# Batch 2's attention turned by VectorE and transfers, its energies in batch 0's mixing

## What was changed

Batch 2's attention is no longer turned by TensorE; VectorE turns it into `attn`, and 16 transfers, in two halves of eight, place it in a new tile `steps`. Its energies move from batch 1's mixing to batch 0's, ahead of `mix(0, 3)`, and batch 3's energies stay in batch 1's mixing. ScalarE's exponentials and normalisation of batch 2 move ahead of its copies of batch 1's turned attention. PSUM banks are assigned anew; the second gate half-block of the feed-forward stage waits for 14 of the 16 additions to x instead of 16. Batch 3's transfers are in two halves with xT(3)'s load between them. x(3)'s load, `down_s`, columns and thirds 9 and 10 have new places in SyncE's list, and thirds 3, 8 and 9 are rounded at other places. Input x of batch 2 is laid out by blocks as batch 3's was.

```diff
 
-        last_attn = ctxT[:, LT:2 * LT, :]
+
+        steps = sb("steps", [P, NT * H], F32)
+        attn_at = [attn, attn, steps[:].rearrange("p (n h) -> p n h", n=NT), ctxT[:, LT:2 * LT, :]]
...
         hT_hi, hT_lo = [[h[:, m, :, :] for h in halves] for m in range(2)]
 
 
-        turned_attn = hT[:, 0, :].rearrange("p (j t c) -> p j t c", t=LT, c=32)
-        last_attnT = hT[:, 1, :].rearrange("p (i k n) -> p i k n", i=4, k=NT)
+        attn_blocks = [attn[:].rearrange("p a (j t c) -> p (a j) t c", t=LT, c=32),
+                       hT[:, 0, :].rearrange("p (j t c) -> p j t c", t=LT, c=32)]
+
+        placed = [steps[:].rearrange("p (i k n) -> p i k n", i=4, k=NT),
+                  hT[:, 1, :].rearrange("p (i k n) -> p i k n", i=4, k=NT)]
 
         silu = attn[:, 0:2, :]
         fused = attn[:, 2:4, :]
-        f_hi = sb("f_hi", [P, 2, L], F16)
-        f_lo = sb("f_lo", [P, 2, L], F16)
-
...
         c_bank = bank[6:8]
         e_bank = bank[4:6] + bank[0:2]
 
-        t_bank = [e_bank, e_bank, [bank[6], bank[7], bank[2], bank[6]]]
-
-        mix_bank = [[bank[2], bank[3], bank[2], bank[3]]] * 2 + [[bank[7], bank[3], bank[2], bank[6]]] * 2
+        t_bank = [e_bank, [bank[6], bank[7], bank[2], bank[6]]]
+
+        mix_bank = [[bank[i] for i in order] for order in ([2, 3, 2, 3], [3, 2, 3, 2], [6, 7, 3, 2], [6, 7, 3, 2])]
         acc_bank = bank[0:4]
         gu_bank = [bank[4:6], bank[6:8]]
...
                                      turned[32 * i:32 * (i + 1), 4 * g:4 * (g + 1), :, :].rearrange("p k t c -> p (k t c)")
                                      ).then_inc(hT_landed[b], 16)
 
-            def place_attn():
-
-                sp.wait_ge(attn_turned, NT)
-                for i in range(4):
+            def place_attn(b, half):
+
+                sp.wait_ge(attn_turned, (b - 1) * NT)
+                for i in range(2 * half, 2 * half + 2):
                     for g in range(4):
-                        sp.dma_start(last_attnT[32 * g:32 * (g + 1), i, :, :].rearrange("p k n -> p (k n)"),
-                                     turned_attn[32 * i:32 * (i + 1), 4 * g:4 * (g + 1), :, :].rearrange("p k t c -> p (k t c)")
-                                     ).then_inc(last_landed, 16)
+                        sp.dma_start(placed[b - 2][32 * g:32 * (g + 1), i, :, :].rearrange("p k n -> p (k n)"),
+                                     attn_blocks[b - 2][32 * i:32 * (i + 1), 4 * g:4 * (g + 1), :, :].rearrange("p k t c -> p (k t c)")
+                                     ).then_inc(attn_landed[b - 2], 16)
 
             def load_column(c):
 
...
             load_column(2)
             load_weights(8)
             load_x(3)
-            load_column(3)
             sp.dma_start(down_s[:], down_scale.rearrange("(a h) -> a h", a=1).broadcast_to([P, H])
                          ).then_inc(down_s_landed, 16)
+            place_attn(2, 0)
+            load_column(3)
+            place_attn(2, 1)
             load_weights(9)
+            load_weights(10)
             load_column(4)
-            load_weights(10)
             load_weights(11)
             load_column(5)
-            place_attn()
+            place_attn(3, 0)
             load_xT(3)
+            place_attn(3, 1)
             load_weights(12)
             place_rows(0)
             for t in range(13, 3 * NJ):
...
                 nc.vector.scalar_tensor_tensor(xr, mix_bank[b][l][:], ln_scale[:, b, l:l + 1], xr,
                                                ALU.mult, ALU.add).then_inc(x1_done, 1)
 
-            def turn_attn():
+            def turn_attn(b):
+                if b == 2:
+
+                    dve.wait_ge(attnT_filled, 2 * NT)
                 for n in range(NT):
-                    dve.wait_ge(attn_done, (NB - 1) * NT + n + 1)
-                    nc.vector.transpose(turned_attn[:, :, n, :], last_attn[:, n, :].rearrange("p (j c) -> p j c", c=32)
+                    dve.wait_ge(attn_done, b * NT + n + 1)
+                    nc.vector.transpose(attn_blocks[b - 2][:, :, n, :], attn_at[b][:, n, :].rearrange("p (j c) -> p j c", c=32)
                                         ).then_inc(attn_turned, 1)
 
             def turn_rows(b):
 
 
                 if b == 0:
-                    dve.wait_ge(attn_turned, NT)
+                    dve.wait_ge(attn_turned, 2 * NT)
                 for l in range(LT):
                     dve.wait_ge(norm_done, b * LT + l + 1)
                     nc.vector.transpose(turned[:, :, l, :], norm[:, l, :].rearrange("p (j c) -> p j c", c=32)
...
             x_parts(1)
             x_statistics(1)
             x1_rows(0, 2)
-
-            x1_rows(0, 3)
-            magic_numbers(5)
-            round_weights(3)
-            x1_rows(1, 0)
             for n in range(NT):
                 energy_max(2, n)
+            magic_numbers(5)
+            x1_rows(0, 3)
+            for n in range(NT):
+                invert_sum(2, n)
+            add_magic(3)
+            turn_attn(2)
+            x1_rows(1, 0)
+            subtract_magic(3)
             magic_numbers(6)
             for l in range(3):
                 h_parts(0, l)
-            for n in range(NT):
-                invert_sum(2, n)
             round_weights(4)
+            x1_rows(1, 1)
             magic_numbers(7)
-            x1_rows(1, 1)
             last = NB - 1
             for n in range(NT):
...
             for n in range(NT):
                 invert_sum(last, n)
             x1_rows(1, 2)
-            turn_attn()
+            turn_attn(last)
             x1_rows(1, 3)
             round_weights(6)
             x_parts(2)
             x_statistics(2)
+            magic_numbers(8)
             x1_rows(2, 0)
             turn_rows(0)
             x1_rows(2, 1)
             x_parts(last)
             x_statistics(last)
             x1_rows(2, 2)
-            magic_numbers(8)
             round_weights(7)
             x1_rows(2, 3)
             bound_products()
             magic_numbers(9)
             x1_rows(last, 0)
             scale_products()
-            add_magic(9)
-            magic_numbers(10)
             for k in range(KT):
                 copy_hT_lo(0, k)
+            magic_numbers(10)
             x1_rows(last, 1)
             x1_rows(last, 2)
             dve.wait_ge(down_s_landed, 16)
             nc.vector.tensor_scalar_mul(down_s[:], down_s[:], -0.5 / W_SHIFT).then_inc(down_s_done, 1)
-            subtract_magic(9)
             x1_rows(last, 3)
+            round_weights(9)
             magic_numbers(11)
 
             def fuse_up(b, j, q):
...
                 normalise(1, n)
             copy_qk(2, 1)
             square_column(0)
-            square_column(1)
-
+
+            for n in range(NT):
+                exponentials(2, n)
+            for n in range(NT):
+                normalise(2, n)
             for k in range(NT):
                 copy_attnT(1, k)
             shift_weights(4)
             shift_weights(5)
-            square_column(2)
-            for n in range(NT):
-                exponentials(2, n)
+            square_column(1)
             copy_qk(3, 0)
             copy_qk(3, 1)
-            for n in range(NT):
-                normalise(2, n)
+            square_column(2)
             shift_weights(6)
-            square_column(3)
 
             for n in range(NT):
                 exponentials(3, n)
             for n in range(NT):
                 normalise(3, n)
-            for k in range(NT):
-                copy_attnT(2, k)
+            square_column(3)
             for l in range(LT):
                 layernorm(0, l)
             shift_weights(7)
             square_column(4)
+            shift_weights(8)
             square_column(5)
-            shift_weights(8)
             shift_weights(9)
             for k in range(KT):
                 copy_hT_hi(0, k)
...
             def energies(b):
                 pe.wait_ge(qk_done, b * 2 + 2)
                 for n in range(NT):
-                    if b == NB - 1:
+                    if b == 1:
+
+                        pe.wait_ge(attnT_done, n + 1)
+                    elif b:
 
                         pe.wait_ge(exp_done, (b - 1) * NT + (n + 1))
-                    elif b:
-
-                        pe.wait_ge(attnT_done, (b - 1) * NT + (n + 1))
                     mm(e_bank[n][:], qT[:, b % 2, n * P:(n + 1) * P], kT[:, b % 2, :], start=True, stop=True
                        ).then_inc(energy_filled, 1)
 
...
                 if b == 0:
                     pe.wait_ge(consts_done, 3)
                 pe.wait_ge(attn_done, b * NT + NT)
-                if b == 2:
-
-                    pe.wait_ge(qk_done, 2 * NB)
-                    pe.wait_ge(x1_done, LT + 3)
+                if b == 1:
+
+                    pe.wait_ge(qk_done, 6)
+                    pe.wait_ge(x1_done, 3)
                 for k in range(NT):
-                    if b == 2 and k == 3:
-                        pe.wait_ge(attnT_done, b * NT + 1)
```

(101 more changed lines are left out.)

## The program it belongs to

```python
def attention(x_normed, ctx):                       # 4 batches; x 512x512, ctx 512x256
    query = einsum('bnc,dc->bnd', ctx, Wq) + bq     # d = 128
    key   = einsum('bnc,dc->bnd', ctx, Wk) + bk
    att   = softmax(einsum('bnd,bmd->bnm', query, key), -1)
    return einsum('bln,bmn->blm', x_normed, att)
x = x + attention(layernorm(x), ctx)
h = layernorm(x)
g = silu((h @ fp8(gate_w)) * gate_scale) * ((h @ fp8(up_w)) * up_scale)   # 512 -> 1536
x = x + (g @ fp8(down_w)) * down_scale                                    # 1536 -> 512
```

## The kernel as it stood

| | |
|---|---|
| median of three runs | 349.8 us (349.2 to 350.08) |
| the profiled execution's own time | 349.75 us |
| its span | 348.0 us |
| TensorE matmul busy | 340.3 us, 98% |
| VectorE, ScalarE, GpSimd busy | 221.6, 176.5, 132.7 us |
| granted TensorE clock, mean | 0.999 of full speed |
| first matmul of the feed-forward stage | 94.12 us from the span's start |
| first `down` matmul | 102.11 us |

### Its profile

The page is one execution under the profiler, slowest core; times in us unless marked ns, Lnnn a source line. Parts: engine busy times, 40 slices in busy tenths (PEclk is TensorE's granted clock), DMA queues, the critical chain, the costliest instruction groups (busy, mean ns, idle before and its releaser), DMA issues.

```text
span 348.0 us, 4274 instructions
## 1 busy us (share of the span) xinstructions
PE 340.3 (98%) x1386; PEld 157.9 (45%) x1409; DVE 221.6 (64%) x346; ACT 176.5 (51%) x266; POOL 132.7 (38%) x94
## 2 busy tenths in 40 slices
PE   8999999999999999999999999999999999999995
PEld 6454544543444444444444444444444444444442
DVE  0699888989988788866546536744662453243246
ACT  2578769742656763733567454545823423422230
POOL 1066624019400100025059825624994029980001
PEclk9999999999999999999999999999999999999999
DMA  7999799357324001200000220000013001520003
GB/s 262 426 417 410 265 390 368 110 160 215 121 60 123 0 0 49 72 0 0 0 0 1 53 68 3 0 0 0 0 37 83 0 2 75 197 90 0 2 0 121
DMA packets 12493, 36.35 MB, mean 104 GB/s; under 512 B 2368, under 2 KB 2624, under 8 KB 10688
## 3 DMA queue, kind: packets, MB, share of 16 engines
q1 hardware_dynamic: 12192, 35.80, 29.6%
q10 hardware_dynamic: 288, 0.39, 0.3%
HBM read 26.75 MB, written 4.19 MB: 89 GB/s over the span
## 4 chain that ended last, share of the span: by engine, by line
PE 87%; DVE 10%; issue 2%; POOL 0%; DVEq 0%
PE bank L1063 23%; PE bank L1064 23%; PE bank L1073 12%; PE bank L1072 10%; PE bank L1012 8%; PE bank L963 4%; PE bank L976 4%; DVE x_all L501 1%; DVE part L427 1%; PE bank L1020 1%; PE bank L991 1%; DVE attnT L744 1%; DVE attnT L739 1%; DVE raw L466 1%; DVE ctxT L517 1%
## 5 line engine op out<-in xcount | busy, mean ns | idle before, releaser
L656 DVE SCALAR_TENSOR_TENSOR attn<-bank,scales,attn 128x512 f32<-128x512 f32 x48 | 36.0, 749 | 72.7 <-PE bank L1064 70.2
L1063 PE MATMUL bank<-hT,gate_q 128*128 128x512 f16 x192 | 72.8, 379 | 0.7 <-DVE x_all L501 0.7
L1064 PE MATMUL bank<-hT,gate_q 128*128 128x512 f16 x192 | 72.8, 379 | 0.0
L1063 PE MATMUL bank<-hT,up_q 128*128 128x512 f16 x192 | 72.8, 379 | 0.0
L1064 PE MATMUL bank<-hT,up_q 128*128 128x512 f16 x192 | 72.8, 379 | 0.0
L902 ACT ACTIVATE f_hi<-attn 128x512 f16<-128x512 f32 x46 | 29.0, 630 | 83.0 <-DVE attn L656 83.0
L1073 PE MATMUL bank<-down_q,f_lo 128*128 (+1 forms) x180 | 68.2, 379 | 1.0
L661 DVE TENSOR_TENSOR f_lo<-attn,f_hi 128x512 f16<-128x512 f32 x46 | 44.1, 960 | 29.9 <-ACT f_hi L902 29.9
L1072 PE MATMUL bank<-down_q,f_hi 128*128 (+1 forms) x165 | 62.5, 379 | 0.2
L899 ACT ACTIVATE attn<-bank,scales 128x512 f32<-128x512 f32 x48 | 32.6, 680 | 40.3 <-PE bank L1064 40.2
L342 POOL TENSOR_TENSOR magic<-magic,raw 128x1024 f32<-128x1024 f32 x18 | 44.5, 2473 | 15.0 <-ACT raw L767 13.5
(11 more groups left out here) (94 smaller groups left out, 410.7 us busy)
## 6 DMA issues: line engine op xcount, KB each, us to landing
raw<-in_w_all SPq DMA_DIRECT2D x18, 512.0 KB, 7.0
column<-in_w_cols SPq DMA_DIRECT2D x6, 1024.0 KB, 11.0
x_all<-in_x_rows SPq DMA_DIRECT2D x4, 1024.0 KB, 12.2
xT<-in_x_cols SPq DMA_DIRECT2D x4, 1024.0 KB, 8.3
ctxT<-ctxT SPq DMA_DIRECT2D x64, 64.0 KB, 2.0
out_x<-x_all SPq DMA_DIRECT2D x12, 256.0 KB, 2.0
ctxT<-in_ctx_cols SPq DMA_DIRECT2D x7, 256.0 KB, 6.9
hT<-hT SPq DMA_DIRECT2D x16, 64.0 KB, 2.0
```

Of the source, the lines that this page charges most:

```text
L656: nc.vector.scalar_tensor_tensor(fused[:, q, :], gu_bank[q][1][:], col(scales, j * 2 + (IT + q)), silu[:, q, :], ALU.mult, ALU.mult).then_ ...
L1063: mm(dst[:], lhsT, hT_hi[b % 2][:, k, :], start=(k == 0), stop=False)
L1064: t = mm(dst[:], lhsT, hT_lo[b % 2][:, k, :], start=False, stop=(k == KT - 1))
```

## On the chip

Run time went up by 0.72%.

The changed kernel takes 352.31 us (median of 6 runs, 352.14 to 353.07), the kernel before 350.05 us beside it: a ratio of the means of 1.0072, 95% interval 1.0057 to 1.0087. It is slower, by 2.3 us of the medians. The profiled execution took 352.18 us, its span is 350.3 us, against 348.0; the first `down` matmul starts at 104.25 us, against 102.11, and from there on both kernels run without a wait of TensorE. So the loss lies ahead of that matmul.

What follows compares the result with a forecast made beforehand. The prediction took TensorE, busy 98% of the span, to bound the kernel. Its terms, -1.8 - 0.7 + 2.7 + 0.4 = +0.6 us, gave 350.3 us, in a range of 348.8 to 352.6.

Steps and rivals of the forecast that it cites:

- the stated range: Whole kernel: 348.8 to 352.6 us, around an expected 350.3 us.
- the likeliest case: Whole kernel: time within 0.3% of the kernel before, chance 0.49, against faster 0.16 and slower 0.35.
- The removed parts: TensorE's list: batch 2's sixteen transposes, 1.8 us, and most of the 0.69 us wait ahead of the second gate half-block.
- The new wait inside batch 1's transposes: TensorE, after mix(0, 3): addition 0.75, normalisations 2.54, copy 0.52, hand-overs 0.3, less 1.4 filled by transposes: 2.7 us.
- less likely, slower end: Behind the new wait: idle 2.7 us might lower the clock for one tile of mixing, giving 353.7 us; slower overall 0.35.
- The price named for it: Mixing behind the idle wait: one tile, 3.4 us, would take twice as long at the lowered clock.
- The wait of the first down block for its operand: First down block: waits perhaps 0.4 us, as third 9 is rounded whole after the last addition.
- The wait ahead of batch 3's mixing: TensorE ahead of batch 3's mixing: the 0.79 us wait stays unchanged in size.
- the prediction's own case of a falling clock: Behind TensorE's idle 2.7 us: a lower clock for one tile of mixing, making the kernel 353.7 us.
- its term: First down block's wait for its operand in the sum: +0.4 us.
- the removed 2.5 us: TensorE's list: -1.8 us for batch 2's transposes and -0.7 us for the wait ahead of the second gate half-block.

Runs made afterwards that it cites:

- the kernel whose trace shows the wait of 1.98 us: Changed kernel with ScalarE's copies before batch 2's normalisation and third 7's first step behind batch 3's maxima: 349.12 us, ratio to before 0.9984.

## Looking back

### Why the outcome lay in the stated range and the likeliest case did not come

The main cause of the loss: VectorE took batch 2's reciprocals after an addition that waits for TensorE's last tile of batch 0, and ScalarE normalised batch 2 before it copied batch 1's turned attention. TensorE, which needs the first of these copies, idled 2.68 us and then ran 3.3 us at 1.2 of 2.4 GHz. With the reciprocals alone moved ahead of that addition the wait was 1.00 us, the clock held, and the kernel took 349.98 us, as before the change (350.02) and not 352.31. With TensorE merely kept at work through the wait, by matmuls whose result nobody reads, it took 350.84 us: 1.5 of the 2.3 us came of TensorE standing idle in the wait and not of the wait's length, and in the traces the difference is the clock (the matmuls behind the wait took 3.9 us and not 5.52). One thing stays open: in two of the six executions of the changed kernel the mean clock is recorded as 1.000, without a fall, and they took 352.14 and 353.07 us, the shortest and the longest of the six. No trace of these two was kept, and the record of the clock can miss a stretch: it says 1.00 at the kernel's start, where 16 matmul records on 128x128 fp32 took 3.51 us, while 22 of that shape took 2.62 in the trace with the wait filled.

Point by point:

- The removed parts were read rightly: batch 2's transposes (1.8 us) and the wait of 0.69 us ahead of the second gate half-block are gone.
- The new wait inside batch 1's transposes was forecast as 2.7 us, from one addition, four normalisations and a copy; it measured 2.68.
- **The step that failed: the idle time was priced at its own length in the sum, and a fall of the clock behind it was kept as the less likely, slower end.** It happened. The four transposes and the tile of mixing behind the wait took 5.52 us instead of 3.9: +1.6 us. The price named for it, one tile at half speed (3.4 us), was too high: only part of the tile ran slow. The trace before could not tell, since it shows no idle time over 0.79 us after TensorE's first matmul. The Trainium skill ("TensorE: Matmul & The Clock Gate", section "What's actually happening") says that the throttled state is the default and that activity releases it; the clock in the trace of the changed kernel agrees: 0.50 behind the wait, 1.00 before it and later.
- The wait of the first down block for its operand, from rounding third 9 as a whole after the last addition, was forecast as 0.4 us and measured 1.20, since that chain hangs on batch 0's rows, which came 4.9 us later and not 3 to 4. With the first half of that rounding put back to its earlier place it measured 0.3, and the kernel took 351.74 us.
- The wait ahead of batch 3's mixing was to stay at 0.79 us and was 0.36: the transfers came later, but TensorE itself was ready for that mixing 2.3 us later than before (81.81 against 79.50 us).

Sum of what was measured: -1.8 - 0.7 + 2.7 + 1.6 + 1.2 - 0.4 = +2.6 us, less some 0.3 by which this execution was ahead at its start (its first transposes stand at 17.00 us, those of before at 17.29): +2.3, as the times have it. The forecast was +0.6 us. The outcome lies within the stated range, but the likeliest case, no change, did not come. That it lay inside was in part luck: the prediction's own case of a falling clock stood at 353.7 us, beyond its upper end of 352.6, and the measured 352.31 came in because the fall cost half of the price named for it, while the first down block's wait cost three times its term. Two of the six executions (352.84 and 353.07 us) lay beyond the range.

Why did the removed 2.5 us not show as a gain once the long wait was mended? Because a second chain runs beside TensorE: batch 3's maxima and normalisation, VectorE's turning, sixteen transfers one after the other, batch 0's rows behind them in the same queue, and VectorE's last additions. With ScalarE's copies put first, TensorE's wait vanished at batch 1 and came back as 3.00 us ahead of batch 3's mixing, with the clock lost there: 351.09 us. Putting a step of weight rounding on VectorE, held up to 2.47 us beside GpSimd, behind batch 3's maxima as well took 2.0 us off that (349.12 us), of which the trace accounts for 1.0 by a shorter wait. With the copies first and, instead, a 1 MB load put between the two halves of the transfers the kernel took 353.33 us, 2.2 us more. What the chain would allow with every one of these orders at once was not tried.

### What to carry to other kernels

Price an idle stretch of TensorE by what its clock does behind it as well as by its length, and where a wait cannot be avoided try idle work in it: here that gave back 1.5 us. Before moving one batch's work ahead of another's, follow on every engine's list which small instruction of the batch that moves now stands behind a wait for another batch: four reciprocals, 0.34 us in all, behind one addition decided this change. And a wait that is removed upstream is only a gain as far as the next chain, here VectorE and the transfer queue, is early enough.

### What the runs showed of the hardware

- In the traces the granted clock fell to 0.50 behind waits of TensorE of 1.98, 2.68, 3.00 and 5.67 us, at a cost of 1.6 to 2.3 us each time; behind waits of 1.00, 1.28 and 1.43 us in the run with the reciprocals first it stayed at 1.00. Not every execution need do the same: of the ten executions of the kernel whose trace shows the wait of 1.98 us, five have a recorded mean clock of 0.999 or 1.000, and the times of these (348.38 to 350.31 us) are not clearly shorter than the others'.
- VectorE's step on 128x1024 int32, 0.69 us alone, took 1.46 to 2.75 us when it began during a GpSimd operation on 128x1024 elements, and ended some 0.6 us after that operation did. The Trainium skill ("SBUF — State Buffer", section "Who interferes with whom") says that the two share a port pair and that, with VectorE in one of its two-port modes, which such a step can enter, whoever comes second is blocked for the other's whole instruction; these rows agree.
- Sixteen transfers within the chip's memory took 0.6 to 0.7 us of issue each and landed 2.0 us after it in the kernel before (median); where eight of the sixteen stood behind two 1 MB loads, the slowest landed 7.8 us after it.
